# One transformer layer over 16 sequences: a layer-norm five slots later, and one FFN output tile in the last step

### What is the reference?

```python
x = hidden                                   # 16 sequences, 512 x 512, f32
x = x + layernorm(attention(layernorm(x)))   # 16 heads of 32; low-rank q, k, v; ALiBi, causal softmax; Wo
x = x + layernorm(ffn(layernorm(x)))
# ffn: gate, up = x @ w_gu.T (512 -> 2 x 1408, FP4 weights); h = silu(gate) * up
#      y = h @ w_down.T (1408 -> 512); y / rms(y)
```

### What was edited?

`LN1_NORM`, the slot of the next sequence's first normalising pass, goes from 48 to 53. The fourth output tile of sequence 14's FFN is left out of step 15 and multiplied in step 16, between the output projection and the norms; its copy, norm and residual add follow in step 16. The residual of sequence 15 is loaded into `xin` in step 15, so that `x1` still holds that of sequence 14. For the four tiles of sequence 15 the mean is taken off the residual ahead, and VectorE does the last scaling and the add in one operation, where GpSimd did the add. Semaphore counts follow. The core of the diff:

```diff
-LN1_SLOT, LN1_POWER, LN1_NORM = 45, 47, 48
+LN1_SLOT, LN1_POWER, LN1_NORM = 45, 47, 53
-FFN_JOBS = {"WO": 0, "F": 4, "D": 4 + 2 * MI}
+FFN_JOBS = {"WO": 0, "D3": 4, "F": 5, "D": 5 + 2 * MI}
+HELD = NT - 1
...
 # TensorE
+                limit = ALL_PRODUCTS if nxt else ALL_PRODUCTS - D_PRODUCTS
...
+                if not att:
+                    open_job(t, j["D3"])
+                    pe.wait_ge(sem["hl"], val("hl", t, 0))
+                    products(bank(t, j["D3"])[:, :], down_terms(HELD)).then_inc(sem["dense"], 1)
...
                     if ffn:
-                        run(cut(slot), cut(slot + 1))
+                        run(min(cut(slot), limit), min(cut(slot + 1), limit))
...
                 if ffn:
-                    run(cut(NS), ALL_PRODUCTS)
+                    run(min(cut(NS), limit), limit)
...
 # VectorE
+                def y_last(i):
+
+                    link(t, nc.vector.tensor_scalar(stage[:, i % 2, :], stage[:, i % 2, :], mv["lo"][:, i, 0:1], None,
+                                                    ALU.subtract))
+                    linked(t)
+                    dve.wait_ge(sem["rs"], val("rs", t, norm_of_y(i, att, nxt)))
+                    nc.vector.scalar_tensor_tensor(stage[:, i % 2, :], stage[:, i % 2, :], rs["lo"][:, i:i + 1],
+                                                   xin[:, i, :], ALU.mult, ALU.add).then_inc(sem["po"], 1)
...
                 if not att:
+                    y_copy(HELD, j["D3"])
+                    y_moments(HELD, j["D3"])
                     for m in range(MI):
                         gate(m)
                         up(m)
                         h_high(m)
+                        if m == 0:
+                            y_norm(HELD, 3, ve["ln1"][:, HELD:NT])
+                        if MI - NT <= m:
+                            i = m - (MI - NT)
+                            link(t, nc.vector.tensor_scalar(xin[:, i, :], xin[:, i, :], ve["ln2"][:, i:i + 1], None,
+                                                            ALU.subtract))
+                            linked(t)
                     for i in range(NT):
-                        y_copy(i)
-                        y_moments(i)
-                        y_norm(i)
+                        y_copy(i, j["D"] + i)
+                        y_moments(i, j["D"] + i)
+                        y_last(i)
                     return
...
 # GpSimd
                 if not att:
+                    power(t, "lo", 3, HELD, NT)
                     for m in range(MI):
                         h_low(m)
+                        if m == 0:
+                            y_add(HELD)
                     for i in range(NT):
-                        power(t, "lo", norm_of_y(i, nxt), i, i + 1)
-                        y_add(i)
+                        power(t, "lo", norm_of_y(i, att, nxt), i, i + 1)
                     return
...
 # SyncE
+                        elif part == 1:
+                            sp.wait_ge(sem["pv"], val("pv", t, X_STAGES))
+                            sp.dma_start(xin[:, :, :], rows(x[t, :, :])).then_inc(sem["xres"], 16)
```

More of the change, by code:

```diff
@@ L40 @@
 COUNTS = {
-    "dense": (0, 13, 43, 43), "freev": (0, 9, 35, 35), "freea": (0, 4, 8, 8), "spare": (0, 4, 4, 4),
+    "dense": (0, 13, 43, 42), "freev": (0, 9, 35, 34), "freea": (0, 4, 8, 8), "spare": (0, 4, 4, 4),
     "sparefree": (0, 4, 4, 4), "hi": (0, 13, 13, 13), "xt": (0, 64, 64, 0),
@@ L46 @@
     "oh": (0, 4, 4, 4), "ol": (0, 4, 4, 4), "kst0": (0, 48, 48, 48), "kst1": (0, 48, 48, 48), "kst2": (0, 48, 48, 48), "kst3": (0, 48, 48, 48), "qstk0": (0, 48, 48, 48), "qstk1": (0, 48, 48, 48), "qstk2": (0, 48, 48, 48), "qstk3": (0, 48, 48, 48), "qstk": (0, 192, 192, 192), "xin": (16, 16, 16, 0),
[3 rows of a table removed]
-    "hl": (0, 0, 11, 11), "chain": (8, 31, 68, 52), "guess": (0, 2, 2, 2), "series": (0, 14, 14, 14),
[3 rows of a table added]
+    "hl": (0, 0, 11, 11), "chain": (8, 31, 68, 48), "guess": (0, 2, 2, 2), "series": (0, 14, 14, 14),
 }
@@ L53 @@
 BOTH_JOBS = {"WO": 0, "C": 4, "Q": 5, "K": 7, "Q1": 11, "V": 13, "F": 17, "D": 17 + 2 * MI}
-FFN_JOBS = {"WO": 0, "F": 4, "D": 4 + 2 * MI}
-TAKES = {"WO": "a", "C": "v", "Q": "v", "K": "v", "Q1": "v", "V": "a", "F": "v", "D": "v"}
+FFN_JOBS = {"WO": 0, "D3": 4, "F": 5, "D": 5 + 2 * MI}
+TAKES = {"WO": "a", "C": "v", "Q": "v", "K": "v", "Q1": "v", "V": "a", "F": "v", "D": "v", "D3": "v"}
 HALF = H * NT // 2
+HELD = NT - 1
 AHEAD = 46
@@ L66, with norm_of_y @@
 LN2 = 0.6931471805599453
-LN1_SLOT, LN1_POWER, LN1_NORM = 45, 47, 48
+LN1_SLOT, LN1_POWER, LN1_NORM = 45, 47, 53
 X_BEFORE = 3
-def norm_of_y(i, nxt):
-    return i + (4 if nxt and i else 3)
+def norm_of_y(i, att, nxt):
+    return i + (4 if nxt and i or not att else 3)
 def norm_of_x(ffn):
@@ L322, in job_q, with residual @@
             return jobs(t)["Q"] + g if g < 2 else jobs(t)["Q1"] + g - 2
+        def residual(att):
+            return x1 if att else xin
         def taken(eng, t, n):
@@ L397, in open_job @@
                 elif "F" in j and n >= j["F"]:
-                    taken(pe, t, (j["V"], j["V"] + 1, j["V"] + 3)[n - j["F"]] if "V" in j else (1, 2, 0)[n - j["F"]])
+                    taken(pe, t, (j["V"], j["V"] + 1, j["V"] + 3)[n - j["F"]] if "V" in j else (1, 2, j["D3"])[n - j["F"]])
                 elif n >= 4:
@@ L405, in open_job @@
                         pe.wait_ge(sem["oh"], val("oh", t, 0))
+                    elif t == B:
+                        taken(pe, t, -1)
                     else:
@@ L439, in unit, with down_terms @@
                 ins.then_inc(s_prep_mm, 1)
+            def down_terms(i):
+                tt = terms(lambda s, m: ht[:, s, m, P * i:P * i + P], lambda s, m: wdn[:, s, m, :], MI - 1)
+                return tt + [(ht[:, s, MI - 1, P * i:P * i + P], wdn[:, 0, MI - 1, :]) for s in range(2)]
             def step(t, att, ffn, nxt):
                 j = jobs(t)
+                limit = ALL_PRODUCTS if nxt else ALL_PRODUCTS - D_PRODUCTS
                 if isinstance(t, int) and t == 0:
@@ L539, in ffn_down @@
                         open_job(t, n)
-                    tt = terms(lambda s, m: ht[:, s, m, P * i:P * i + P], lambda s, m: wdn[:, s, m, :], MI - 1)
-                    tt += [(ht[:, s, MI - 1, P * i:P * i + P], wdn[:, 0, MI - 1, :]) for s in range(2)]
+                    tt = down_terms(i)
                     pe.wait_ge(sem["hl"], val("hl", t, (b + 2) // 3))
@@ L1040, in finish_logs, with y_copy, y_moments @@
                     nc.vector.tensor_tensor(h3, log, h2, ALU.subtract).then_inc(sem["mh"], 1)
-                def y_copy(i):
-                    n = j["D"] + i
+                def y_copy(i, n):
                     dve.wait_ge(sem["dense"], val("dense", t, n + 1))
-                    dve.wait_ge(sem[f"out{i % 2}"], val(f"out{i % 2}", t, 16 * (i // 2)))
+                    if not att and n == j["D3"]:
+                        dve.wait_ge(sem["out1"], val("out1", t, 0))
+                    else:
+                        dve.wait_ge(sem[f"out{i % 2}"],
+                                    val(f"out{i % 2}", t, 16 * (i // 2) + (16 if i % 2 and not att else 0)))
                     nc.vector.tensor_tensor(stage[:, i % 2, :], bank(t, n)[:, :], down_row[:, :],
                                             ALU.mult).then_inc(sem["freev"], 1)
-                def y_moments(i):
-                    taken(dve, t, j["D"] + i)
+                def y_moments(i, n):
+                    taken(dve, t, n)
                     moments(t, "lo", lambda i: stage[:, i % 2, :], [i])
@@ L1061, in y_moments, with y_norm @@
                     nc.vector.scalar_tensor_tensor(q, var, 1.0 + EPS, q, ALU.mult, ALU.add).then_inc(sem["ve"], 1)
-                def y_norm(i):
-                    dve.wait_ge(sem["rs"], val("rs", t, norm_of_y(i, nxt)))
+                def y_last(i):
[5 more added lines that the diff above has]
+                                                   xin[:, i, :], ALU.mult, ALU.add).then_inc(sem["po"], 1)
+                def y_norm(i, k, mean):
+                    dve.wait_ge(sem["rs"], val("rs", t, k))
                     q, rstd = ve["lo"][:, i:i + 1], rs["lo"][:, i:i + 1]
-                    link(t, nc.vector.scalar_tensor_tensor(q, mv["lo"][:, i, 0:1], rstd, ve["ln2"][:, i:i + 1],
+                    link(t, nc.vector.scalar_tensor_tensor(q, mv["lo"][:, i, 0:1], rstd, mean,
                                                            ALU.mult, ALU.add))
@@ L1091, in step @@
                     for i in range(NT):
-                        nc.vector.scalar_tensor_tensor(x1[:, i, :], z[:, i, :], rs["ln2"][:, i:i + 1], x1[:, i, :],
-                                                       ALU.mult, ALU.add).then_inc(sem["add2"], 1)
+                        nc.vector.scalar_tensor_tensor(residual(att)[:, i, :], z[:, i, :], rs["ln2"][:, i:i + 1],
+                                                       residual(att)[:, i, :], ALU.mult, ALU.add).then_inc(sem["add2"], 1)
```

(31 more changed lines are left out.)

### What did one profiled run look like?

One profiled execution on the slowest core, in us unless ns is written; L12 is line 12 of the kernel. 1 busy time (PEld: TensorE's weight loads), 2 busy tenths in 40 slices (PEclk: granted clock), 3 DMA queues, 4 the chain that ended last, 5 costly groups with the idle time before them and its releaser, 6 DMA issues.

```text
span 2447.5 us, 37627 instructions
## 1 busy us (share of the span) xinstructions
PE 2328.7 (95%) x12590; PEld 1046.6 (43%) x12590; DVE 1649.6 (67%) x4461; ACT 1347.7 (55%) x3749; POOL 688.5 (28%) x948
## 2 busy tenths in 40 slices
PE   7699999999999999999999999999999999999988
PEld 3344343444434444343444434344343444434433
DVE  7867676676767756676676767766676776757543
ACT  4747466474745647365473745647365573746610
POOL 6522323132231312323132232312323132232322
PEclk8799999999999999999999999999999999999999
DMA  5030121303122030221303022130221303022000
GB/s 149 19 79 26 53 53 36 87 19 75 31 61 61 28 95 19 53 53 37 85 21 85 18 70 53 36 87 19 58 47 44 79 28 81 18 67 53 19 18 17
DMA packets 162591, 124.50 MB, mean 51 GB/s; under 512 B 85967, under 2 KB 136271, under 8 KB 162383
## 3 DMA queue, kind: packets, MB, share of 16 engines
q1 hardware_dynamic: 161534, 121.32, 20.0%
q10 hardware_dynamic: 864, 0.79, 0.2%
HBM read 38.42 MB, written 16.78 MB: 23 GB/s over the span
## 4 chain that ended last, share of the span: by engine, by line
PE 82%; DVE 11%; issue 2%; ACT 2%; POOL 2%; DMA 0%; SPq 0%; DVEq 0%; POOLq 0%; ACTq 0%
PE dense L411 61%; PE psO L411 4%; PE psO L619 4%; PE score L605 3%; PE low L588 3%; PE score L588 3%; DVE st_ln L857 2%; DVE xin L868 1%; DVE xin L1217 1%; POOL late L1360 1%; DVE early L1215 1%; PE low L605 1%; DVE st_lo L857 1%; DVE late L1048 1%; DVE early L1217 1%
## 5 line engine op out<-in xcount | busy, mean ns | idle before, releaser
L411 PE MATMUL dense<-arena,wgu 128*128 128x512 f16 x3872 | 921.1, 378 | 0.9 <-DVE arena L959 0.9
L411 PEld LDWEIGHTS dense<-arena,wgu 128*128 128x128 f16 x3872 | 374.5, 97 | 398.7 <-issue 7.6
L411 PE MATMUL dense<-wdn,arena 128*128 128x512 f16 x2048 | 531.0, 386 | 2.6 <-POOL arena L1354 2.6
L1354 POOL TENSOR_TENSOR arena<-late,arena 128x512 f16<-128x512 f32 x176 | 203.6, 1157 | 844.0 <-DVE arena L995 631.6
L1170 DVE CUSTOM_DVE_ANT_0 low<-low,mmax 128x128 f32<-128x128 f32 (+3 forms) x672 | 278.4, 435 | 209.6 <-PE low L588 209.4
L803 ACT ACTIVATE arena<-score 128x512 f32<-128x512 f32 (+3 forms) x672 | 280.1, 438 | 201.9 <-PE score L605 201.4
L729 ACT ACTIVATE low<-low,ncol 128x128 f32<-128x128 f32 (+3 forms) x672 | 300.5, 447 | 115.7 <-DVE ncol L1170 107.2
L729 ACT ACTIVATE score<-score,ncol 128x384 f32<-128x384 f32 x352 | 214.2, 609 | 142.7 <-DVE ncol L1170 142.0
L411 PEld LDWEIGHTS dense<-wdn,arena 128*128 128x128 f16 x2048 | 195.7, 99 | 190.2 <-issue 25.8
L1170 DVE CUSTOM_DVE_ANT_0 score<-score,mmax 128x384 f32<-128x384 f32 x352 | 214.5, 648 | 73.8 <-PE score L588 70.4
L1417 POOL TENSOR_SCALAR_AFFINE_SELECT arena<-arena 128x512 f32<-128x512 f32 x240 | 172.3, 720 | 254.1 <-ACT arena L803 254.1
(11 more groups left out here) (212 smaller groups left out, 2890.9 us busy)
## 6 DMA issues: line engine op xcount, KB each, us to landing
qst<-arena SPq DMA_DIRECT2D x384, 64.0 KB, 2.1
kst<-arena SPq DMA_DIRECT2D x186, 128.0 KB, 2.6
xin<-x SPq DMA_DIRECT2D x16, 1024.0 KB, 5.5
late<-x SPq DMA_DIRECT2D x64, 256.0 KB, 2.8
out<-late SPq DMA_DIRECT2D x64, 256.0 KB, 2.0
qst<-mrow SPq DMA_DIRECT2D x96, 8.0 KB, 1.9
wgu<-wo_t SPq DMA_DIRECT2D x1, 1024.0 KB, 13.1
wgu<-wq_down SPq DMA_DIRECT2D x1, 768.0 KB, 4.7
```

Source lines behind the costliest of these rows:

```text
L411: ins = nc.tensor.matmul(dst, w, a, start=first and k == 0, stop=last and k == len(tt) - 1)
L1354: nc.gpsimd.tensor_tensor(ht[:, 1, m, :], tb[:, m % 2, :], ht[:, 0, m, :], ALU.subtract).then_inc(sem["hl"], 1)
```

### How long did it take before?

| | before |
|---|---|
| median of 3 runs (lowest to highest) | 2448.92 us (2447.31 to 2451.41) |
| profiled execution, its span | 2449.21 us, 2447.5 us |
| TensorE (PE) busy | 2328.7 us, 95% |
| VectorE (DVE), ScalarE (ACT), GpSimd (POOL) busy | 1649.6, 1347.7, 688.5 us |
| PE idle before L619, for the mask L1417, whole span | 57.9 us |
| granted clock of PE, mean of the span | 0.979 |
| granted clock, 2170 to 2175 and 2175 to 2180 us (step 14) | 0.68 and 0.64 |
| granted clock, 2348 to 2356 us (last step, transposes from 2352.36) | 0.50 |

### What did the forecast say?

TensorE was taken to bound the kernel, busy 95% of the span. From 2448.9 us, 91 for the 14 steps and 4.5 for one-time savings were subtracted, giving 2353.4; predicted 2353 us, range 2344 to 2372.

### What happened to the run time?

The kernel now needs 3.2% less time.

| | before | after |
|---|---|---|
| median of 4 runs (lowest to highest) | 2448.57 us (2447.31 to 2451.41) | 2370.24 us (2367.39 to 2372.17) |
| ratio, 95% interval | | 0.9678 (0.9661 to 0.9694) |
| profiled execution's span | 2447.5 us | 2370.4 us |
| TensorE busy | 2328.7 us, 95% | 2310.9 us, 97% |
| mean granted clock | 0.979 | 0.986 |

The change takes 78.3 us off. The lower half of the table adds up to each span. The two spans differ by 77.1 us: the 14 steps give 77.6, step 0 gives 3.3, and the last two steps together lose 3.7.

The account below looks back on a forecast made before the run.

Parts of the forecast that it names:

- the 91 predicted: Steps with a next sequence: 14 x 6.8 = 95 us saved by the slot move, less 4 us held back.
- The main cause: Step 14: VectorE's normalising passes delay the second FFN tile's norm, GpSimd's add and the mask; TensorE waits 3.84 us.
- the pace of step 15: Attention stretch: 24.7 us in step 15 against 31.4 in step 14; each of 14 steps should come near the former.
- the 4 us kept back: Reserve for new small waits, taken off the 95 us saving of the 14 steps.
- 14 times 6.8 us: Attention stretch: step 14's excess of 6.8 us over step 15, saved in each of 14 steps, 95 us.
- predicted 4.5 us: Last two steps: together the one-time savings from 32 moved products, the clock and the last tile's residual add.
- taking 32 products out of step 15: End of step 15's attention: products of about 0.213 us leave; the mask chain lets about 2.1 us show.
- they refill the wait for the norms: Last step: the moved products fill 6.8 of the 10.9 us in which TensorE waits for the norms.
- the last residual add on VectorE: Last tile: its add leaves GpSimd (1.26 us and a hand-over), saving 1.4 us.
- the clock might stay up: Last step's transposes, where the clock had fallen to 0.50: they end up to 1.5 us sooner, counted as 1.

### Why the range held and the point was too low

Predicted were 2353 us, measured 2370.24 (and, against another chip's 2451.58, 2366.26). The range ended at 2372, so it held by 1.8 us, with little to spare. By the traces, the gain in the 14 steps was 13.4 us less than the 91 predicted, the moved tile and the last two steps came out 8.2 us worse than predicted, and 3.3 us in step 0, which the prediction did not count, made up for part of that.

**The main cause, named rightly.** As predicted, in steps 1 to 14 VectorE's passes that normalise the next sequence stood ahead of the second FFN tile's norm. GpSimd adds that tile's residual and masks the probabilities in one order, so the masks stood behind an add that waited for VectorE, and TensorE waited 3.84 us for them in each of the 14 steps: 57.9 us for masks in all, 6.7 after. With the slot move alone the kernel took 2368.57 us where the kernel before took 2452.49, so all of the gain is the move's. With the passes left where they were and only GpSimd's add put behind two more masks it took 2375.73 us against the same 2452.49: it is the order on GpSimd, not VectorE's load, that held TensorE. In step 14 of the kernel before, three of the four passes (L868) stand ahead of the norm (L1070), and two masks (L1417) behind the add that waits for it:

```profile
2160.89 0.77 DVE L868 TENSOR_SCALAR xin<-xin,mv_ln,rs_ln 128x512 f32<-128x512 f32 x1
...
2165.52 0.54 DVE L868 TENSOR_SCALAR xin<-xin,mv_ln,rs_ln 128x512 f32<-128x512 f32 x1
...
2168.60 0.54 DVE L868 TENSOR_SCALAR xin<-xin,mv_ln,rs_ln 128x512 f32<-128x512 f32 x1
...
2170.49 0.55 DVE L1070 TENSOR_SCALAR late<-late,rs_lo,ve_lo 128x512 f32<-128x512 f32 x1
...
2172.57 1.86 POOL L1417 TENSOR_SCALAR_AFFINE_SELECT arena<-arena 128x512 f32<-128x512 f32 x2
```

**That each step would come to the pace of step 15** held: from its first product with `wkv` to the output projection a step takes 130.25 us after, step 15 took 130.12 before. The passes do fit in the 8.7 us that VectorE was idle at this place of step 15, but only just: they were said to need 7 to 8 us and took 8.7, from 2091.53 to 2100.20 in step 14. No new wait came in the 14 steps but one of 1.5 us for a transfer; the 4 us kept back for such waits were not needed.

**The term that was mis-sized: 14 times 6.8 us.** Each of the 14 steps was said to lose 6.8 us, the excess of step 14 over step 15. It was read off step 14 alone, and step 14 is the dearest. Step lengths before, first product with `wkv` to the next: step 14 147.24 us, eleven others 146.4 to 146.8, steps 2 and 7 144.78; all but one of them take 140.62 after. So the excess is 6.6 us in step 14, 4.2 where only the wait stands, and 5.8 mostly. The wait is 3.84 us in every one; the rest is what the clock does after it. Windows of before, behind the wait of step 2 (418 to 424) and that of step 3 (564 to 570):

```profile
564.00:566.00 2.00, 2.00 (x11) 0.54 (x12) 0.44 (x1) 0.48 (x1) 0.94 (x1) 0.53 0.80 258
566.00:568.00 2.00, 2.00 (x7) 0.80 (x6) 0.00 (x0) 0.72 (x3) 0.00 (x0) 0.62 0.00 0
...
418.00:420.00 2.00, 0.82 (x10) 0.29 (x11) 1.64 (x2) 0.00 (x0) 2.00 (x3) 1.00 0.42 139
420.00:422.00 2.00, 2.00 (x11) 0.86 (x9) 0.00 (x0) 1.61 (x4) 0.17 (x1) 1.00 0.32 123
```

After the same wait the granted clock went to its lower level (1.2 GHz) in step 3 and stayed at the upper (2.4 GHz) in step 2. All 14 steps fit this: over the 6 us from about the wait's end the mean granted clock is 1.00 in steps 2 and 7, 0.72 in eleven others and 0.53 in step 14. The Trainium skill ("TensorE: Matmul & The Clock Gate", Part 1) says that K, the pulses passed out of eight, is only ever 4 or 8, and that the window it is set from runs free, so that its effect varies from run to run. The trace agrees: 0.50 or 1.00 wherever a stretch of the profile holds no change, and different falls behind equal waits, here within one execution. That the free-running window is the reason no run here shows. In the sum: 77.6 us measured for the 14 steps (in them one 1.7 us longer step, with a 1.5 us wait for a transfer, at step 12), 95 predicted, 91 with the reserve.

**Step 0 was left out.** The passes also stood ahead of a weight conversion (L935) in step 0, for which TensorE waited 3.15 us. That wait went, and step 0 is 3.3 us shorter. It was readable in the kernel before:

```profile
126.69 1.27 DVE L868 TENSOR_SCALAR xin<-xin,mv_ln,rs_ln 128x512 f32<-128x512 f32 x1
...
129.38 0.68 DVE L935 SCALAR_TENSOR_TENSOR wdn<-dense,wdn 128x512 f16<-128x512 f32 x1
...
130.21 0.72 PE L438 MATMUL dense<-id,arena 128*128 128x128 f32 x4 [3.15 <-DVE wdn L935]
```

**The moved tile: predicted 4.5 us, measured none.** Alone it gave a ratio of 0.9997 (0.9988 to 1.0006). On one chip the full change took 2366.26 us and the slot move alone 2368.15, with overlapping intervals. By steps of that part of the prediction, in the full change's first trace:

- that taking 32 products out of step 15 lets 2.1 us show: 1.8 us did;
- that they refill the wait for the norms: the wait went from 10.89 to 4.30 us, as computed;
- that the last residual add on VectorE saves 1.4 us: last copy to the end went from 7.7 to 6.5 us, 1.2;
- that the clock might stay up behind the wait for the norms, worth 1 us: wrong in sign in this trace. It fell at about 2270.9, 2.4 us into the new wait, and was still low until about 2281, so the transposes ran slow as before, and the first 4 us of FFN matmuls did 11 instead of 19. The stretch up to the down products' first matmul grew by 2.0 us. The tile is not the only way to that loss: the slot move alone had 1.7 of it in one of its two traces, and the tile without the slot move had almost none of it;
- that TensorE waits for masks at step 15's end without these products was in the 2.1 us, but what the waits do to the clock was not priced. It waits 0.98 and 1.89 us, the clock falls, and the output projection takes 13.1 instead of 10.4 us. With the last mask put ahead of the add, the projection took 10.4 us at a clock of 1.00, and the kernel 2364.57 us against 2452.49.

The other 1.7 us of that trace's loss, a slow start of the down products behind a 2.80 us wait (2.62 before), were not there in the full change's second trace: they are part of what varies between executions, and so is the difference between a loss of 3.7 us in one trace and none in the other. The last two steps varied by 1.8 us between the traces of kernels without the moved tile too, so a gain or a loss of that size by the tile is not told from these traces.

### What carries over to other kernels?

Where two kinds of work share one engine's order, follow each wait of the bounding engine one step further: what stood ahead of its releaser, and what that waited for. Either order can be mended, here the producer's slot or the consumer's queue, each worth over 75 us. When an excess is to be multiplied by a number of steps, read the length of all of them and not of the step nearest the end: here the waits were equal and what they cost was not. Work taken from under a wait uncovers the wait at the old place: price both ends, the clock included.

### What did the runs show of the hardware?

- Equal waits of 3.84 us cost 4.2 us where the clock stayed (2 steps of 14) and 5.8 to 6.6 where it fell (12 steps), within one execution.
- Two waits of 0.98 and 1.89 us with 0.6 us of matmuls between them were followed by a clock of 0.50 in all three traces that had them: for 6.8 us in one, where it fell inside the second wait, and for 3.4 us in the two others, where it fell after it. A single wait of 0.97 us at the same place, in one trace, was not.
- In the kernel before, VectorE's copy of a 128x512 f32 tile to f16 took 0.43 us in most places, and 1.37 us in each of the 14 steps where GpSimd's add of two f32 tiles ran beside it; that add took 1.49 us then, against 1.27 elsewhere:

```profile
2169.18 0.43 DVE L1215 TENSOR_SCALAR xin<-xin 128x512 f16<-128x512 f32 x1
...
2171.53 1.37 DVE L1215 TENSOR_SCALAR xin<-xin 128x512 f16<-128x512 f32 x1
```

  The Trainium skill ("GPSIMD Engine Reference", Specifications) says that the two engines share their interfaces to SBUF; the trace agrees with it in that both are slower side by side.
